# Four batches per core: a finer interleaving of their steps on every engine

## What was changed

The four order strings are replaced by others, with the same number of each letter, so every engine does the same instructions in another order. The lists of steps are the same; only the places at which the plan counts a result as ended move: the two halves of a score pair (S, A1, S2, S3) now end with their own step and no longer with the step after it, and g1 ends with its first "down" step. The banks are dealt anew. The semaphores still decide when a bank is written again.

In the first string of TensorE the second "s", which multiplies by w_mod, has position 26 before and 27 after (counted from 0). Ahead of it stood A 7, B 4, C 3, D 3 steps, and now stand A 10, B 9, C 3, D 3; an "e" ahead of it is no work for TensorE. In ScalarE's string the first "e", which waits for the adjacency data, stood behind A 8, B 5, C 3, D 3 steps, and now stands behind A 14, B 10, D 3. The front's steps are, in order: stat, unit, turn, qk 0, v 0, qk 1, S 0, v 1, E 0, I 0, ...

```diff
@@ -83,8 +83,8 @@
             begins, ends = {"qk": ([f"q_{c}", f"k_{c}"], [f"q_{c}", f"k_{c}"]),
                             "T": ([("T", 2 * c)], [("T", 2 * c)]),
                             "T'": ([("T", 2 * c + 1)], [("T", 2 * c + 1)]),
-                            "S": ([("S", 2 * c), ("S", 2 * c + 1)], [("S", 2 * c)]),
-                            "E": ([], [("S", 2 * c + 1)]),
+                            "S": ([("S", 2 * c), ("S", 2 * c + 1)], [("S", 2 * c), ("S", 2 * c + 1)]),
+                            "E": ([], []),
                             "I": ([], []),
                             "v": ([f"v_{c}"], [f"v_{c}"]),
                             "a": ([f"a_{c}"], [f"a_{c}"])}[what]
@@ -100,7 +100,7 @@
         fs = [f"f{l}_{c}" for c in (2 * i, 2 * i + 1)]
         steps.append(Step("up", (l, i), fs, fs))
     for i in range(2):
-        steps.append(Step("down", (l, i), [f"g{l}"] if i == 0 else [], [f"g{l}"] if i == 1 else []))
+        steps.append(Step("down", (l, i), [f"g{l}"] if i == 0 else [], [f"g{l}"] if i == (l != 1) else []))
     if l == 0:
         steps.append(Step("back", l, ["z0"], ["z0"]))
     return steps
@@ -108,8 +108,8 @@
 
 def mid_steps():
     return (mlp_steps(0) + norm_steps(2)
-            + [Step("qk1", 0, ["q1", "k1"], ["q1", "k1"]), Step("v1", 0, ["v1"], ["v1"]), Step("A1", 0, ["A1"], []),
-               Step("E1", 0, [], ["A1"]), Step("T1", 0, ["T1"], ["T1"]), Step("a1", 0, ["a1"], ["a1"]),
+            + [Step("qk1", 0, ["q1", "k1"], ["q1", "k1"]), Step("v1", 0, ["v1"], ["v1"]), Step("A1", 0, ["A1"], ["A1"]),
+               Step("E1", 0, [], []), Step("T1", 0, ["T1"], ["T1"]), Step("a1", 0, ["a1"], ["a1"]),
                Step("o1", 0, ["o1"], ["o1"])]
             + mlp_steps(1))
 
@@ -121,8 +121,8 @@
             w = s - lag
             if not 0 <= w < 2 * size:
                 continue
-            begins, ends = {"S2": ([("A", 2 * w), ("A", 2 * w + 1)], [("A", 2 * w)]),
-                            "E2": ([], [("A", 2 * w + 1)]),
+            begins, ends = {"S2": ([("A", 2 * w), ("A", 2 * w + 1)], [("A", 2 * w), ("A", 2 * w + 1)]),
+                            "E2": ([], []),
                             "T2": ([("T", 2 * w)], [("T", 2 * w)]),
                             "T2'": ([("T", 2 * w + 1)], [("T", 2 * w + 1)])}[what]
             steps.append(Step(what, w, begins, ends))
@@ -151,7 +151,7 @@
             ends.append(("T3", s - 4))
         if s < units:
             begins += [("S3", s), ("S3", s + 1)] if s % 2 == 0 else []
-            ends.append(("S3", s))
+            ends += [("S3", s), ("S3", s + 1)] if s % 2 == 0 else []
         steps.append(Step("u3", s, begins, ends))
     steps.append(Step("y3", 0, ["y3"], ["y3"]))
     return steps
@@ -180,39 +180,39 @@
 ORDERS = {
     "PE": (
-        "seeeeeeeeAABBCCDDAAADABCABsBBBABCAAAAAAAAAADBBBBCCACAAAAAACBDDDAAAAAABBBBCCBCAAABDABBABBBBAJJDDDBDDB"
...
+        "AeDBAABCBAAAABBDBCDBBsBAAACsAAAAADeBCAAABCAACACBDeAeeAABCDAAAADBAACsBBCDABBeDACBABeAABBBAeBCBDDAJDDB"
...
     "DVE": (
-        "AsADBADCABCADABCABsBBeBAAABCBeAAABeAAeeAAAAADBBBeCCeCAAeAAAAACDDCDCABAABAAABCCCBBBBADDDABABBBBBBAJDD"
...
+        "AACBCsBBADADAABABBBADAAAsACAAABAACBeAeCBBAeCADACeBAADAACBACDeAACBAAADBBABseABADDBABBBDBeABCBCADBJBDB"
...
     "ACT": (
-        "AAABBBCCCDDDssssAAABBAAeAAeBeBBBBCCeAAAeAAAAAeDDeBBeeACACCAAAAACCBDAADDDDAAAABBBBBCAAAAAAJJJBBBBBBBD"
...
-        "CCCCCCLLLJJJJSSSKKKKTTTMMMMMMMMTTSSLLLLLLLLTTMMMTTTMTTMMMMMMSLLLTSSTTTTTLSSSLLLLLLSSTTMMMMVVVSSSSSTT"
...
+        "sBAADBDBAAABAABBDBAAABABAAABeeACACDCAeAABACeDCeAACABCACCCBAAeAsDAABAABBDBDBDAAesBBBABBABABeCDDDCBBDB"
...
+        "CJMKJKJCMSSCCKCMKMTTMMTLLLTSSSMLTLMMTTLMLMLMTTLMLTTTMSTLSLTSMMSTTLMSLLSSLMMSTLMMSMLLMVTSVLTLTSTTLTLS"
...
     "POOL": (
-        "ssssAAAAAAAADDDDDDDDBBBBBBBBCCCCCCCCeeeAAAAAAABBBBBBBeeeAAAAAAAeeeAAAAAACCCCCCCAAAAAAAAABBBBBBBDDDDD"
...
+        "AssCABADAAABADBBBAAAsCABCAABeeAAABAADBDACeACeAeCBACAAABCAACeCADBCBABAACDDDBBBCABCBBeDAADBBBBAADBsCDD"
...
 BANK_OF = (
-    "3456702134567021346702134701253470152340761523047652034765023765102367150236715023716504237165042317"
...
+    "3456702143567035267107534705123475602375236074513261405367120543652307421352431653247160247356012475"
...
```

More of the change, by code:

```diff
@@ L188 @@
+        "BBBDBCDDBDsDBBCJBBCJBCJJBKDDKCJJDJCKJDDeDKDJJKCCJKKCJKJKDKDDDCCCKDCJDKJKCKCJCDJKDJKCDKDCCKKKJJCDJCJD"
+        "KCCKKMMJMKCKMCJTSTMTSMSLMTLLSMMMTLLTLTLMTMSTLMMTLLTMSSSTMTLMMLMMTSLLSSLTTTSMTMLSLTMTLSLTMSLLMVVTTTSL"
+        "VLccVSSLVScVVcVLUcUUUVUVUUVUcVSVcUVUVcSVUUSUVVVVcVUcScSUcVUbVUUUVbfcUbUfbUbfUUbdfffdfdbdddddffbdbdfb"
+        "fdbfbdbfd"
     ),
     "DVE": (
-        "AsADBADCABCADABCABsBBeBAAABCBeAAABeAAeeAAAAADBBBeCCeCAAeAAAAACDDCDCABAABAAABCCCBBBBADDDABABBBBBBAJDD"
-        "DJBBBDBBBDDJJJJDDDDBCBCCssCBBKDKCCCJKKKKDJJDDDDDJeJCJKJJDKKCCCKJJDDDDDKCCCKKJKCKKJJCCCCCDJKDKKJJJJKD"
@@ L192 @@
-        "KKKKDMCMCJSKMMMMTSCTCLTMSLTMMLLLLTSSMTTMTTTTTLMMLLSSLMMMSSSSSLTLLMMMLMMMMMTLLTTTSLTTLLTTTTLSMVSLLLLV"
-        "TSVSccSSVVLUcVVUVVVVVUcUUcccUUVcUUUUUSSSSUVcVccVVUVVUVVVVSccUUbVUUbfUUUUfbbbUfdbdfdffffdddddbbdfbffd"
-        "dbbffbbdd"
+        "AACBCsBBADADAABABBBADAAAsACAAABAACBeAeCBBAeCADACeBAADAACBACDeAACBAAADBBABseABADDBABBBDBeABCBCADBJBDB"
+        "DDBBBsBJBDDCCBBJeDDCCBJJDJCBKJKDDJJKDKJDKDKDJCCCeJDDKCKKJJDKCJKDCCCDCKDKKJCJKCDJKJDKCDJDCJKCKDKJDJKM"
+        "MKKJCKCCCJSMKMTSCTCLTSMLMMLTLMMLTSMTMLLTTTTMLMMLMSSTSLLTMTMSMSMLTMLLTMLMTSSMLTMTSSLLTTLSTLMTVSLVTTSL"
@@ L195 @@
+        "VScLVcSLLUVcVVUUVcUVVcUUVUVVcUSSUcVUVcUUVVVSSUVVcccVUSSUcVVUUbVUUbfUbUfbbfUUUbdfdfdfffdddddbbdfbffdb"
+        "dfbcbfddb"
     ),
     "ACT": (
-        "AAABBBCCCDDDssssAAABBAAeAAeBeBBBBCCeAAAeAAAAAeDDeBBeeACACCAAAAACCBDAADDDDAAAABBBBBCAAAAAAJJJBBBBBBBD"
-        "BDDBBBBBDDDDBDBBBBBKKKCCDCCCCDJJJJJJJJCDDDDDCCKKKKKKKKDDJJJCCDJDDDCCCCJJJJJJKKKCKCCCCDKKKKKKDDDDDMMM"
-        "CCCCCCLLLJJJJSSSKKKKTTTMMMMMMMMTTSSLLLLLLLLTTMMMTTTMTTMMMMMMSLLLTSSTTTTTLSSSLLLLLLSSTTMMMMVVVSSSSSTT"
-        "TTcccccLLLLUUUVVSSVVUUVcVVVVcUUVUUUUVVVVVUccUSUUUUUSSSbbbbbVVcccVVVVfffffUUcUUUUdddddbbffffddddbbdfb"
@@ L201 @@
-        "ffddbbfbd"
+        "sBAADBDBAAABAABBDBAAABABAAABeeACACDCAeAABACeDCeAACABCACCCBAAeAsDAABAABBDBDBDAAesBBBABBABABeCDDDCBBDB"
+        "BDABJDBDJDDBJCBBCCBCJBCJBDDDJDDJCKKDKsKKKJJJJCDJKKCKCJCJDKCJDDDDKKCKJCKJDCKDCKDCKCJCJDKKDDJCKKDCMMJJ"
+        "CJMKJKJCMSSCCKCMKMTTMMTLLLTSSSMLTLMMTTLMLMLMTTLMLTTTMSTLSLTSMMSTTLMSLLSSLMMSTLMMSMLLMVTSVLTLTSTTLTLS"
+        "TcLVLVSSUUVVVUccUVScVVUcVcUVVcUVUUUVVUUceUcSUUSScVUUVVcVVVSUUVcUVUfcbbbUbbUUfbddfffdffdddbddffbdbffb"
+        "dfbdbbdfd"
     ),
     "POOL": (
-        "ssssAAAAAAAADDDDDDDDBBBBBBBBCCCCCCCCeeeAAAAAAABBBBBBBeeeAAAAAAAeeeAAAAAACCCCCCCAAAAAAAAABBBBBBBDDDDD"
@@ L205 @@
[L205 to L208, removed]
+        "AssCABADAAABADBBBAAAsCABCAABeeAAABAADBDACeACeAeCBACAAABCAACeCADBCBABAACDDDBBBCABCBBeDAADBBBBAADBsCDD"
+        "ABBDDBBBBJDJeJDBJBBJBBDBJeKKJCJKKKJDJKDCDCCKCJJDDJDCJKDDKJKCJCCCDDDDKKDJCKCCKDKJJKKDDJKCDJJCCKDJCDKJ"
@@ L209 @@
+        "CMCMKCCKKCJKMSKTSLSTTLTSMTMMMMLMLSTLLTTTMSSLSLTLMMMLMTSMTLMMLTTSLSMTMMMMSTLMMLTLMLSLLSTLSLVSVSSLTSLL"
+        "TLTVSVSTTSTVcUcVcUVVcVUUVccVVUUVVVSUUUccVUUVSUbbUUUccVUUUbcUcUVbbVUUUVVUVdVfcfffdfbddfddffddbbdfbfdd"
+        "bdbbbfffd"
     ),
@@ L211 @@
 BANK_OF = (
-    "3456702134567021346702134701253470152340761523047652034765023765102367150236715023716504237165042317"
-    "5604231756423175014623014762503250146750167453107642531074625310476253104762534120675341206753140267"
-    "5314026753026751265473127402742460572365407271327156043271504623715046237150462315730154706315427063"
-    "01256245736012457360245713062457130624513706241570632457062453702645137026451370"
+    "3456702143567035267107534705123475602375236074513261405367120543652307421352431653247160247356012475"
+    "1347065417362054176320574132073416250713462730514760325417605376250473162045731624051627430516274305"
+    "6214375621430267530751630243043725034751423017653014203657142057361240573624107536241207431257065405"
+    "67301465214724730657316204573614205761420573612045736104517045361704523617042635"
 )
```

## The computation

```python
def L0(x, c):   # 16 heads of 64, MLP 512
    mod = silu(c) @ W_mod + b_mod          # shift, scale, gate, twice
    x = x + g_msa * attention(modulate(layernorm(x), sh_msa, sc_msa))
    return x + g_mlp * ff(modulate(layernorm(x), sh_mlp, sc_mlp))
def L1(x, c):   # one head of 128, rmsnorm with FiLM, MLP 512
    x = x + softmax(q @ k.T * D ** -0.5) @ v @ proj_w + proj_b
    return x + gelu(film(rmsnorm(x)) @ w1 + b1) @ w2 + b2
def L2(x, c):   # 16 heads of 8, layernorm with ada shift, scale, gate, MLP 512
    ...
def L3(v, q, adj):  # graph attention, 16 heads of 8, first 20 nodes as keys, two directions
    self_feat = concat(v, q) @ W_self.T + b_self
    for d in range(2):
        A = adj if d == 0 else swap(adj)   # (N, 20, 11 labels), int32
        aff = where(A.sum(-1) > 0, qh @ kh, NEG) + (A @ w_bias + b_bias)
        output += softmax(aff) @ kv, projected per head
    return v + relu(output)
x = L3(L2(L1(L0(x, c), c), c), c, adj)
```

## Baseline

| | |
|---|---|
| median of 3 runs | 204.67 us (204.4 to 205.66) |
| profiled execution, span | 206.2 us (slowest core; the eight cores took 199.0 to 206.2) |
| PE busy | 175.0 us (85%), 1435 matmuls |
| DVE, ACT, POOL busy | 139.2, 120.4, 71.0 us |
| chain that ended last | PE 55%, DVE 19%, ACT 8%, DMA 7%, issue 5% |

### Its profile

How to read it: one execution, slowest core, us unless ns; L and a number is a source line. 1 busy time by engine, 2 the same in 40 slices (tenths; PEclk the granted TensorE clock), 3 DMA queues, 4 the chain that set the end, 5 groups by cost and what they waited for, 6 DMA issues and landing times.

```text
span 206.2 us, 4387 instructions; the slowest of 8 cores (199.0 to 206.2 us)
## 1 busy us (share of the span) xinstructions
PE 175.0 (85%) x1435; PEld 145.3 (70%) x1435; DVE 139.2 (68%) x512; ACT 120.4 (58%) x454; POOL 71.0 (34%) x146
## 2 busy tenths in 40 slices
PE   3891999999999999799999898894977999893493
PEld 3791999988888987568986676694755788771161
DVE  0661059996477788777799745799773367899942
ACT  3014038779558599666237999664779774413351
POOL 7410037735244321733252112243222112335640
PEclk9999559999999999789999969999597599955555
DMA  4999970000000000000000000000000000000001
GB/s 77 251 306 254 251 237 6 3 3 0 3 0 3 0 2 3 2 0 3 0 0 5 0 0 5 0 0 0 3 2 0 3 0 5 0 0 0 0 3 51
DMA packets 5917, 7.63 MB, mean 37 GB/s; under 512 B 515, under 2 KB 4920, under 8 KB 5768
## 3 DMA queue, kind: packets, MB, share of 16 engines
q1 hardware_dynamic: 5896, 7.36, 13.0%
HBM read 7.09 MB, written 0.26 MB: 36 GB/s over the span
## 4 chain that ended last, share of the span: by engine, by line
PE 55%; DVE 19%; ACT 8%; DMA 7%; issue 5%; POOL 2%; SPq 2%; DVEq 0%; POOLq 0%
DMA w_mod<-in_w_mod 7%; PE bank L949 6%; PE bank L993 5%; PE bank L963 4%; PE bank L985 4%; PE bank L1008 4%; PE bank L1002 4%; PE bank L1084 3%; PE bank L933 3%; PE bank L1178 3%; DVE space L1493 3%; PE bank L1019 3%; ACT space L866 3%; PE bank L927 2%; PE bank L941 2%
## 5 line engine op out<-in xcount | busy, mean ns | idle before, releaser
L651 POOL TENSOR_TENSOR rstd<-veps,half 128x1 f32<-128x1 f32 x24 | 13.2, 550 | 42.4 <-DVE veps L1249 23.5
L866 ACT ACTIVATE space<-bank,negmax 128x128 f32<-128x128 f32 x64 | 23.1, 424 | 4.2 <-DVE negmax L1392 4.2
L702 POOL TENSOR_TENSOR space<-space,frinv 128x256 f32<-128x256 f32 x32 | 19.2, 612 | 18.2 <-DVE frinv L1289 17.8
L812 ACT ACTIVATE space<-bank,fnegmax 128x128 f32<-128x128 f32 x64 | 22.6, 376 | 4.2 <-DVE fnegmax L1284 4.2
L837 ACT ACTIVATE mhid<-bank,col 128x128 f32<-128x128 f32 x48 | 14.0, 368 | 14.2 <-PE bank L963 14.1
L949 PE MATMUL bank<-mhT,w_qkv 128*128 128x128 f32 x128 | 18.9, 302 | 1.0 <-issue 1.0
L949 PEld LDWEIGHTS bank<-mhT,w_qkv 128*128 128x128 f32 x128 | 17.5, 215 | 1.8 <-issue 1.3
L866 ACT ACTIVATION_READ_ACCUMULATOR space<-bank,negmax 128x1 f32 x64 | 16.7, 265 | 0.0
L823 ACT ACTIVATE space<-bank 128x256 f32<-128x256 f32 x16 | 6.1, 395 | 16.8 <-PE bank L949 16.6
L927 PE MATMUL bank<-ident,mz 128*128 128x128 f32 x36 | 10.6, 309 | 5.8 <-DVE mz L1257 2.6
L1284 DVE TENSOR_REDUCE fnegmax<-bank 128x2 f32<-128x256 f32 x32 | 12.0, 418 | 5.0 <-PE bank L993 5.0
(11 more groups left out here) (175 smaller groups left out, 455.0 us busy)
## 6 DMA issues: line engine op xcount, KB each, us to landing
w_qkv<-in_w_qkv SPq DMA_DIRECT2D x1, 1152.0 KB, 8.3
w_mod<-in_w_mod SPq DMA_DIRECT2D x1, 896.0 KB, 15.2
w_up<-in_w_up SPq DMA_DIRECT2D x1, 768.0 KB, 9.2
w_down<-in_w_down SPq DMA_DIRECT2D x1, 768.0 KB, 10.9
w_out<-in_L_cond_W_out SPq DMA_DIRECT2D x1, 512.0 KB, 11.9
w_l<-in_w_l SPq DMA_DIRECT2D x2, 256.0 KB, 8.9
w_raw<-in_w SPq DMA_DIRECT2D x1, 512.0 KB, 5.8
adj<-in_mask_BxSxSx_ik SPq DMA_DIRECT2D x1, 440.0 KB
```

The costliest lines, as they stand in the source:

```text
L651: pool.tensor_tensor(w[g].rstd[:, stat, 0:n], w[g].veps[:, stat, 0:n], half[:, 0:n], ALU.pow).then_inc(rstd_ready.of(g), 1)
L702: pool.tensor_tensor(p, p, wide(w[g].frinv[:, u, :], D), ALU.mult).then_inc(fnormed.of(g), 1)
L812: ins = act.activation(w[g].fprobs[:, u % NP, b, :], P.bank(("S", u))[:, tok(b)], ACT.Exp, bias=w[g].fnegmax[:, u, b:b + 1], accum_out=w[g ...
L866: ins = act.activation(w[g].probs[:, u % NP, i, :], P.bank(("A", u))[:, tok(i)], ACT.Exp, bias=w[g].negmax[:, u, i:i + 1], accum_out=w[g]. ...
```

## Forecast, written ahead of the run

The prediction took TensorE to bound the kernel nearly everywhere but at its two ends. It summed 3.5 us for the w_mod wait and 2.5 for the clock, less 1: 204.7 - 5 = 199.7 us, range 194.5 to 205.

## Measured

Run time went down by 7.7%.

The changed kernel takes 189.38 us (188.79 to 189.72) against 205.16 us: 15.8 us less, ratio 0.923, 95% interval 0.919 to 0.928. The prediction was 199.7 us, range 194.5 to 205.

What follows compares the result with a forecast made beforehand.

Steps and rivals of the forecast that it cites:

- 4.2 us hole: TensorE idles at its second "s" step, at 16.3 us, waiting for w_mod; filling it was to save 3.5 us.
- the half clock behind it: After the w_mod wait, TensorE runs at clock 0.51 until 31 us; up to 5 us to win, 2.5 counted.
- TensorE is busy 50.55 of 53 us: Between 41 and 94 us TensorE bounds the kernel at clock 0.97, so reordering can win little there.
- the 1 us taken off for what follows it: Softmax latencies decide between 140 and 160 us, where reordering may give or take 2 us; 1 us deducted.
- five steps of two batches: Three v, one qk, one S of batches A and B, before TensorE's second "s": 3.7 us of work moved.
- ScalarE's "e" step: ScalarE's first adjacency step, which held it until 26.02 us, now stands behind more softmax and copy steps of A and B.
- The rival that made it slower: Early bank hand-on and neighbours' waits cause 1 us stalls over the TensorE-bound middle, ending at 207 us; slower by over 1%: 0.16.

## Review

### Why the prediction missed: right way, size too small

The main cause of the 15.8 us is that the new order lets TensorE wait less for its operands in the long stretch where it reads as busy. Of 17.8 us between the kernel before and the changed orders beside it (207.21 and 189.41 us), 12.6 us remain when every engine keeps the old order for its first 38 to 55 of 409 places and follows the new one behind them (194.58 us). Below, TensorE's work is counted by the spacing that its matmuls reach in unbroken runs at full clock, 111 ns for most, which makes 128 us in either kernel by estimate; what a run takes beyond that is waits and half clock.

**What held.** The prediction said faster, and that the 4.2 us hole in which TensorE waits for the modulation weights (w_mod) and the half clock behind it would shrink, for 6 us. The first 20 us of TensorE's work lost 16.1 us to waits and half clock before and 9.8 after: 6.3 us. The size of that term was right, in part by luck, as the reason for it was incomplete (below); with the old first tenth of the order put back the kernel took 194.58 instead of 189.41 us, 5.2 us at the end.

**What failed.** The step "TensorE is busy 50.55 of 53 us, so a finer order of the same instructions can win little there", with its term of about zero, and the 1 us taken off for what follows it. The outcome lies mainly there: waits and half clock between 20 and 100 us of work fell by 10.0 us (26.7 to 16.7), and in the last 28 us, where 1 us was taken off, by another 2.4 us (27.1 to 24.7). The error was to take a busy TensorE for one at its rate. A float32 matmul is shown 275 ns long and the next may start after 111 ns, so short waits for operands vanish in the lengths. Counted from the starts, TensorE waited some 24.3 us between 20 and 100 us of its work before, and 16.7 after. The signs stood in the windows of before: on the slowest core 463 matmuls in the 53 us from 41 to 94 us, with the weight loads busy for 42.61 us only; with the change there are 515 and 46.43 on the slowest core.

**The reason of the hole was told too simply.** The five steps of two batches put ahead of the w_mod matmuls do not win by themselves. With that move alone, the steps that sum the adjacency labels ("e") a few places later on ScalarE and VectorE and the rest old, the kernel took 206.43 against 207.21 us, no difference: the w_mod matmuls fell from 6.08 to 3.30 us, and then ScalarE waited 5.05 us for the adjacency data at its "e" step and TensorE 3.25 us for a softmax that GpSimd had behind its own "e" steps. The prediction had named ScalarE's "e" step as a help to the five steps, not as the wait that would take the hole's place.

**The rival that made it slower**, banks handed on too early and more steps behind a neighbour's wait, did not show: the time fell, the waits between 20 and 100 us of work fell with it, and with the orders of the change and another deal of the banks the time was 189.41 us.

**Why the middle is faster.** Not because turns are finer as such. With about 70 of TensorE's 300 working steps displaced by one or two places, at the same mean run of one batch, the kernel took 199.32 us: TensorE's order alone can spoil 10 us of the gain. A kernel with runs longer than before on three engines took 196.83 us, still 10.2 us under the kernel before, but it leaves out an order on VectorE and computes a wrong result, so it is a hint and no proof. What fits all runs is that it counts whether a step comes up on its engine when its operands are there, as an engine that waits at one step holds all behind it. Whether the gain in the middle came from TensorE's order or from the others' is open: an engine with the other kernel's order closes a circle of waits, so there is no such run. Nor is it settled why the longer runs cost 7.4 us.

**The half clock** gave part of it: on the mean of the cores it added 18.3 us before and 9.2 after by the count above, an estimate; where only the wider spacing of matmuls is charged, the fall is 6 to 7 us and not 9. Which order it follows is visible (140 to 160 us: 0.74 before, 1.00 after on core 4), but no run changed the clock alone, so its share as a cause of its own is not shown.

### What to carry to other kernels

Judge an engine that a pipelined instruction keeps "busy" by the starts of its instructions: charge each the spacing that its line reaches in an unbroken run, and call the rest waiting. Here 85% busy hid enough waiting for an order of the same instructions to win 7.7%. On engines that go through a fixed order, place a step where its operands are just ready, and don't use the length of turns as the measure; where nothing but that order keeps a read behind a write on one engine, keep it when steps are moved; and when one wait is filled, look at once for the next, here the adjacency data behind w_mod.

### What the runs showed that I had not expected

A new order is not a sum of its pieces: the new start ahead of the old order made the kernel slower by 1.0% (209.62 against 207.21 us), and ahead of the new order faster by 5.2 us.

The clock also fell without a pause of TensorE that the profile shows. In the changed kernel, core 4, the engine was busy for all of 16.3 to 31 us, and the granted clock of 20.5 to 31 us was 0.75 all the same; its level fell from 2.4 to 1.2 GHz while the last few of the 28 matmuls of 4 columns on w_mod ran. On core 0 of the same run it stayed at 1.00 from 20 to 40 us:

```profile
20.00:40.00 20.00, 20.00 (x199) 18.59 (x198) 15.30 (x61) 15.13 (x70) 12.64 (x21) 1.00 0.49 144
```

And a granted clock of 1.00 near the start need not mean full pace. On core 4 of the changed kernel the windows from 12 to 15 and from 20 to 22 us both read 1.00, and yet 8 matmuls on w_qkv took twice as long at 13.02 us as at 20.20 us. The record of the clock begins only at 18.8 us there; ahead of it the spacing tells the pace.

```profile
13.02 2.05 PE L949 MATMUL bank<-mhT,w_qkv 128*128 128x128 f32 x8 [0.95 <-issue]
...
20.20 1.06 PE L949 MATMUL bank<-mhT,w_qkv 128*128 128x128 f32 x8
```
